# A chunk's eighth rows as a transfer of its own, and a fifth scale-and-shift on GpSimd, in a four-layer normalise-and-convolve kernel

### What does this kernel compute?

```python
def conv(x, W):                       # x is already normalised
    mask = (x >= 0).astype(x.dtype)
    att = mask.reshape(b, cin, 3, h // 3, 3, w // 3).mean(axis=(3, 5)).reshape(b, cin, 9)
    att = 9 * softmax(att, axis=2) - 1.0
    att = 1.0 + sigmoid(att).reshape(b, cin, 3, 3)
    wmod = W[None] * att[:, None]
    return conv2d_per_image(x, wmod, padding=1)

for W in (W0, W1, W2, W3):
    x = x + conv(group_norm(x, 8 groups, eps=1e-5), W)
```

### What was edited?

Every chunk's eighth rows go in one transfer to the next cells, on a semaphore of their own; it is issued in the next chunk's turn, after that chunk's wait for the ring and before its wait for the low part. A chunk's other rows remain two transfers. The high part of chunk c waits for the transfers of chunk c-4 and its edge, no longer for those of chunk c-3. TensorE's even half waits for both semaphores. Chunk 2 joins the chunks whose scale-and-shift runs on GpSimd.

```diff
-POOLED = (4, 6, 8, 10)
+POOLED = (2, 4, 6, 8, 10)
-MOVES = (4, 3, 3, 3)
-LAST = 2
+MOVES = 2
+EDGES = (1, 1, 1, 2)
+LAST = 1
...
+            def move_edge(c):
+                slot = c % SLOTS
+                done, cell = edge_moved[slot], CB * slot
+                sp.dma_start(ring[0:32, 0, cell + 1:cell + 1 + CB, :], stage[112:P, :, cell:cell + CB, :]).then_inc(done, 16)
+                if c == NC - 1:
+                    sp.dma_start(ring[0:32, 0, 0, :], zero_in).then_inc(done, 16)
+                    sp.dma_start(ring[32:64, 0, CELLS, :], zero_in).then_inc(last_moved, 16)
+                elif slot == SLOTS - 1:
+                    sp.dma_start(ring[0:32, 0, 0, :], stage[112:P, :, CELLS - 1, :]).then_inc(done, 16)
+
             def move(k, c, first=False):
-                done, slot = moved[c % SLOTS], CB * (c % SLOTS)
+                done, cell = moved[c % SLOTS], CB * (c % SLOTS)
+                here = slice(cell, cell + CB)
+                if not (first and c < SLOTS - 1):
+                    sp.wait_ge(even_step, thirds(NW * k + KK * (c - SLOTS) + KK - 1))
+                    sp.sem_inc(sp_passed, 1)
+                if not (first and c == 0):
+                    move_edge((c - 1) % NC)
                 sp.wait_ge(low_done, NC * k + c + 1)
                 sp.sem_inc(sp_passed, 1)
-                if not (first and c < SLOTS - 1):
-                    sp.wait_ge(even_step, thirds(NW * k + KK * (c - SLOTS) + KK - 1))
-                here = slice(slot, slot + CB)
                 sp.dma_start(ring[32:P, 0, here, :], stage[0:48, :, here, :]).then_inc(done, 16)
                 sp.dma_start(ring[:, 1, here, :], stage[48:112, :, here, :]).then_inc(done, 16)
-                if slot:
-                    sp.dma_start(ring[0:32, 0, here, :], stage[112:P, :, slot - 1:slot + CB - 1, :]).then_inc(done, 16)
-                else:
-                    sp.dma_start(ring[0:32, 0, 1:CB, :], stage[112:P, :, 0:CB - 1, :]).then_inc(done, 16)
-                    if c == 0:
-                        sp.dma_start(ring[0:32, 0, 0, :], zero_in).then_inc(done, 16)
-                    else:
-                        sp.dma_start(ring[0:32, 0, 0, :], stage[112:P, :, CELLS - 1, :]).then_inc(done, 16)
-                        sp.dma_start(ring[0:32, 0, CELLS, :], stage[112:P, :, CELLS - 1, :]).then_inc(last_moved, 16)
-                        sp.dma_start(ring[32:64, 0, CELLS, :], stage[0:C, :, 0, :]).then_inc(last_moved, 16)
-                if c == NC - 1:
-                    sp.dma_start(ring[0:32, 0, CELLS, :], stage[112:P, :, CELLS - 1, :]).then_inc(last_moved, 16)
-                    sp.dma_start(ring[32:64, 0, CELLS, :], zero_in).then_inc(last_moved, 16)
+                if c and not cell:
+                    sp.dma_start(ring[32:64, 0, CELLS, :], stage[0:C, :, 0, :]).then_inc(last_moved, 16)
...
# in normalise, ahead of the high part
-                if c >= 3:
-                    act.wait_ge(*moved_by(c - 3, k))
+                if c >= SLOTS:
+                    act.wait_ge(*moved_by(c - SLOTS, k))
+                    act.wait_ge(*edge_moved_by(c - SLOTS, k))
                 elif not first:
-                    act.wait_ge(*moved_by(c - 3 + NC, k - 1))
-                if c % SLOTS == SLOTS - 1 and not (first and c < SLOTS):
-                    act.wait_ge(last_moved, 16 * LAST * (TURNS * k + c // SLOTS))
+                    act.wait_ge(*moved_by(c - SLOTS + NC, k - 1))
+                    act.wait_ge(*edge_moved_by(c - SLOTS + NC, k - 1))
+                if c == 2 * SLOTS or c == 0 and not first:
+                    act.wait_ge(last_moved, 16 * LAST * (TURNS * k + c // SLOTS - 1))
...
# TensorE, ahead of the even half of a chunk
-                                    after = even_window // KK + 1
-                                    if 0 < after < SLOTS:
-                                        pe.wait_ge(moved[after], 16 * MOVES[after] * turns + 16 * MOVES[after])
+                                    even_c = even_window // KK
+                                    pe.wait_ge(edge_moved[even_c], 16 * EDGES[even_c] * turns + 16 * EDGES[even_c])
+                                    if even_c < SLOTS - 1:
+                                        pe.wait_ge(moved[even_c + 1], 16 * MOVES * turns + 16 * MOVES)
                                     else:
                                         pe.wait_ge(last_moved, 16 * LAST * turns + 16 * LAST)
```

More of the change, by code:

```diff
@@ L151, in build @@
         moved = [sem(f"moved{i}") for i in range(SLOTS)]
+        edge_moved = [sem(f"edge_moved{i}") for i in range(SLOTS)]
         last_moved = sem("last_moved")
@@ L187, in moved_by, with edge_moved_by @@
             turn, slot = divmod(c, SLOTS)
-            return moved[slot], 16 * MOVES[slot] * TURNS * k + 16 * MOVES[slot] * (turn + 1)
+            return moved[slot], 16 * MOVES * TURNS * k + 16 * MOVES * (turn + 1)
+        def edge_moved_by(c, k):
+            turn, slot = divmod(c, SLOTS)
+            return edge_moved[slot], 16 * EDGES[slot] * TURNS * k + 16 * EDGES[slot] * (turn + 1)
         def evacuated(k, c):
@@ L294, in _ @@
                     move(PHASES - 1, i + MOVE_AHEAD)
+                elif i + MOVE_AHEAD == NC:
+                    sp.wait_ge(even_step, thirds(NW * (PHASES - 1) + KK * (NC - SLOTS) + KK - 1))
+                    move_edge(NC - 1)
             for c in range(NC - STORE_AT, NC):
@@ L718, in _ @@
                             pe.wait_ge(banks_free, 2 * SLOTS * turns + 2 * c + 1)
-                            pe.wait_ge(moved[c], 16 * MOVES[c] * turns + 16 * MOVES[c])
+                            pe.wait_ge(moved[c], 16 * MOVES * turns + 16 * MOVES)
                             pe.sem_inc(pe_passed, 1)
```

### Where does the old version spend its time?

The page is one execution under the profiler, slowest core; times in us unless marked ns, Lnnn a source line. Parts: engine busy times, 40 slices in busy tenths (PEclk is TensorE's granted clock), DMA queues, the critical chain, the costliest instruction groups (busy, mean ns, idle before and its releaser), DMA issues.

```text
span 4517.3 us, 258705 instructions
## 1 busy us (share of the span) xinstructions
PE 3485.9 (77%) x111208; PEld 1838.6 (41%) x111208; DVE 3202.2 (71%) x5105; ACT 3249.3 (72%) x2390; POOL 3091.1 (68%) x2127
## 2 busy tenths in 40 slices
PE   4788668886778866788668886678866888668886
PEld 2444334443344433444334443344433444334443
DVE  8777577775677756777577775777757777487777
ACT  6888558884588855888558885688856788468875
POOL 4787557875578754788557785588745787457884
PEclk9999899998899988999989998999989999889999
DMA  7566985669856698566985669866697566976667
GB/s 251 142 159 162 307 249 150 160 159 296 254 149 159 158 303 251 146 159 162 310 250 148 165 163 309 242 150 162 174 310 229 149 158 176 308 232 154 162 186 247
DMA packets 316942, 921.39 MB, mean 204 GB/s; under 512 B 52256, under 2 KB 70816, under 8 KB 316704
## 3 DMA queue, kind: packets, MB, share of 16 engines
q1 hardware_dynamic: 316704, 919.40, 72.4%
HBM read 154.75 MB, written 150.99 MB: 68 GB/s over the span
## 4 chain that ended last, share of the span: by engine, by line
PE 39%; issue 21%; SPq 15%; DMA 10%; POOL 6%; DVE 5%; ACT 3%; POOLq 0%; DVEq 0%; ACTq 0%
PE ps L651 37%; DMA ring<-stage 10%; SPq L229 4%; SPq L233 3%; SPq L237 3%; DVE over L440 2%; POOL normed L591 2%; DVE image L402 2%; ACT dump L312 1%; SPq L228 1%; POOL stage L597 1%; SPq L231 1%; SPq L238 1%; POOL weights L584 1%; SPq L219 1%
## 5 line engine op out<-in xcount | busy, mean ns | idle before, releaser
L651 PE MATMUL ps<-ring,weights 64*32 64x512 f16 x110688 | 3407.1, 393 | 870.8 <-DMA ring<-stage 487.8
L597 POOL TENSOR_TENSOR stage<-normed,stage 128x1536 f16<-128x1536 f32 x768 | 2324.8, 3034 | 799.5 <-ACT stage L329 766.0
L651 PEld LDWEIGHTS ps<-ring,weights 64*32 64x32 f16 x110688 | 1758.1, 93 | 2427.3 <-issue 1743.7
L402 DVE SCALAR_TENSOR_TENSOR image<-ps,image 128x1024 f32<-128x1024 f32 (+1 forms) x1536 | 1435.0, 955 | 913.1 <-PE ps L651 898.0
L329 ACT ACTIVATE stage<-image,shift,scale 128x1536 f16<-128x1536 f32 x768 | 1289.7, 1684 | 906.9 <-DMA ring<-stage 885.8
L440 DVE TENSOR_SCALAR_CACHE_REDUCE over<-image,mean 128x2048 uint8<-128x2048 f32 x585 | 1370.9, 2343 | 11.5 <-DVE negmean L427 3.6
L312 ACT ACTIVATE dump<-image,center 128x3072 bf16<-128x3072 f32 x392 | 1111.9, 2837 | 60.6 <-issue 34.8
L319 ACT ACTIVATE normed<-image,shift,scale 128x1536 f32<-128x1536 f32 x512 | 850.9, 1662 | 220.6 <-POOL shift L558 170.9
L591 POOL TENSOR_SCALAR normed<-image,scale,shift 128x1536 f32<-128x1536 f32 x256 | 417.9, 1632 | 36.2 <-issue 36.1
L416 DVE TENSOR_REDUCE sums<-image 128x1 f32<-128x1536 f32 x205 | 351.8, 1746 | 21.5 <-issue 21.4
L584 POOL COPY weights<-wnext 128x128 f16<-128x128 f16 x384 | 106.1, 295 | 176.7 <-PE ps L651 161.1
(11 more groups left out here) (38 smaller groups left out, 534.9 us busy)
## 6 DMA issues: line engine op xcount, KB each, us to landing
ring<-stage SPq DMA_DIRECT2D x768, 386.0 KB, 4.3
ring<-stage SPq DMA_DIRECT2D x768, 289.5 KB, 4.0
image<-x_dram SPq DMA_DIRECT2D x192, 768.0 KB, 7.6
out_dram<-image SPq DMA_DIRECT2D x192, 768.0 KB, 7.4
ring<-stage SPq DMA_DIRECT2D x576, 96.5 KB, 4.3
ring<-stage SPq DMA_DIRECT2D x192, 72.4 KB, 4.0
ring<-stage SPq DMA_DIRECT2D x448, 24.1 KB, 2.8
ring<-zero_dram SPq DMA_DIRECT2D x128, 24.1 KB, 2.8
```

Of the source, the lines that this page charges most:

```text
L402: nc.vector.scalar_tensor_tensor(out=rows, in0=ps[:, bank + first:bank + end, :].rearrange("p j x -> p (j x)"), scalar=1.0 / WSCALE, in1=rows,
L597: nc.gpsimd.tensor_tensor(staged(1, c), by_third(normed[c % 2][:, :]), staged(0, c), ALU.subtract).then_inc(low_done, 1)
L651: yield nc.tensor.matmul(ps[32 * quad:32 * quad + 32, bank, :].rearrange("p (b w) -> p b w", w=TW), weights[half][HALF * half:HALF * half ...
```

### What were the times without the change?

| | before |
|---|---|
| device time, median of 3 runs (lowest to highest) | 4517.34 us (4513.06 to 4531.16) |
| the profiled execution's own time | 4519.07 us |
| its span in the trace | 4517.3 us |
| TensorE matmul busy | 3485.9 us (77%) |
| VectorE busy | 3202.2 us (71%) |
| ScalarE busy | 3249.3 us (72%) |
| GpSimd busy | 3091.1 us (68%) |
| DMA queue of the kernel, packets' time as a share of 16 engines' span | 72.4% |
| moved by that queue | 919.40 MB |
| chain that ended last, largest shares | PE 39%, issue 21%, sync queue 15%, DMA 10%, GpSimd 6% |

### Faster or slower?

Faster: a run takes 2.9% less time than it did.

The changed kernel takes 4389.06 us (median of 4 runs, 4380.77 to 4391.12) against 4517.37 us before: ratio 0.9707, 95% interval 0.9683 to 0.9732, about 128 us less.

A forecast was written before the change was run, and what follows sets the result against it. It took the matrix engine to be held up by its feed, a loop through ScalarE, GpSimd and transfers. Saving 1.8 us in each of 48 phases, about 85 us, gave 4432 us, 8 in 10 between 4340 and 4550.

The forecast's parts named there:

- the matrix engine was held up by its feed: Matrix engine at the main line: 487.8 of its 870.8 us of idle time ends with a staged-to-ring transfer.
- the gain comes from ScalarE refilling a stage slot a chunk earlier: Stage slots: ScalarE, waiting 885.8 us for transfers, is released up to a chunk earlier where the low part came last.
- after a late low part fewer issues remain: Sync queue: only two issues of about 0.6 us follow a late low part; the 1.4 us edge issue precedes the wait.
- the fifth scale-and-shift is covered by shorter waits of GpSimd: GpSimd before the change of weights: most of its 2.93 us wait for ScalarE should shrink, covering the added 1.63 us.
- The warning that GpSimd has no slack ahead of the change of weights: Other side: ScalarE comes no earlier, 1.63 us delays all 64 changes of weights, about 4600 us; slower given 0.24.
- phases with loads and stores change little: Phases with loads and stores: the DMA engines are full there, so little changes.
- The sum, 85 us from 48 quiet phases at 1.8 us: Phases without loads or stores: 1.8 us saved in each of 48, from 7.6 us of transfer waits a phase.

### Why the prediction had the side right and the main cause wrong

The main cause of the 128 us is the order of issues on the sync queue. The eighth rows of a chunk, whose data is ready a chunk earlier, used to be issued behind the wait for the next chunk's low part; now they go out ahead of it. At chunks 4 and 8, where the ring begins a new turn, this cut the row of issues behind the late low part from six (5.6 us) to three (2.8 us), and the last transfer landed 1.5 us sooner (5.44 instead of 6.94 us after the low part). In the 40 phases without loads and stores, called quiet below, the matrix engine's waits for transfers fell with it from 149.7 to 43.1 us. Putting these issues back behind the wait, with nothing else altered, cost 85 us (4474.26 against 4389.06 us); issuing only the two 24 KB transfers of chunks 4 and 8 early, in the kernel before, gained 112 us (4399.64 against 4511.31 us) without a transfer less. Without the fifth scale-and-shift, which works against it, the rest of the change gains 158 us. The parts do not add up exactly.

The prediction, point by point:

- That the matrix engine was held up by its feed was right. Its busy time stayed (3407.1 to 3403.8 us), and its wait for transfers fell from 487.8 to 328.4 us.
- That the gain comes from ScalarE refilling a stage slot a chunk earlier was wrong, and is the step of the prediction that failed. With the new transfers and the old, longer wait for the slots the kernel took 4389.94 us, no slower than the changed kernel. ScalarE then waited 696.5 us for transfers instead of 411.6 us. That wait was large in the profile, but ScalarE had time to spare: ahead of the late low parts of chunks 4 and 8 GpSimd never waited for it, in any of the 80 cases in the quiet phases before the change.
- That after a late low part fewer issues remain was right. It was named in passing and not sized, and it was read for an ordinary chunk, where one 1.4 us issue goes; the first chunks of a turn, where three go, were not looked at, though the chain of waits led through just these issues.
- That the fifth scale-and-shift is covered by shorter waits of GpSimd was wrong. By itself it made the kernel before 48 us slower (4560.45 us), and taken out of the changed kernel it brought 4354.37 us, so it cost about 35 us there (in the profiled executions 47.5 us in the quiet phases, less 16.7 us that it saved in the others). The matrix engine's wait for new weights grew from 150.9 to 182.4 us, and around that wait its granted clock fell to 1.2 GHz in 9 of the 40 quiet phases, in none without the fifth; matmul busy time was 3403.8 against 3379.5 us. The clock was in no term of the prediction. The warning that GpSimd has no slack ahead of the change of weights was right, at a third to a half of the 104 us that it would cost in full.
- That phases with loads and stores change little was wrong. They gave 82 of the 130 us in the profiled executions, with the DMA engines moving more in them (295 to 323 GB/s in the phases compared). Part is the order of issues: 24 us came back when it was undone, 41 us came with the two early transfers alone, and 16.7 us came with the fifth scale-and-shift, which takes an operation off ScalarE (added alone to the kernel before, it saved 16.5 us there). How the rest divides between fewer transfers and a queue that reaches its loads and stores earlier stays open. That the number of transfers can matter there was seen when one more per chunk cost 78 us in these phases and 6 us in the quiet ones.
- The sum, 85 us from 48 quiet phases at 1.8 us, was too small and put in the wrong place. Loads or stores are issued in three phases of each eight, not in two, so there are 40 quiet phases; they gave 48 us, or 95 us without the fifth scale-and-shift (2.4 us each). That the sum still came within 43 us of the measured time was in part luck: what it counted on brought nothing, what it named in passing brought most of the gain, and the cost that it took to be covered was 35 us.

### What carries over to other kernels?

Where an in-order queue waits for its latest input, issue ahead of that wait whatever does not need it, and look for the iteration with the longest row of issues behind the wait (here the wrap of a ring), not the ordinary one. A long wait in a profile is a price only if its engine, or one that it feeds, is late: before a change is built on it, see whether the consumer was then waiting too. Judge a bundle part by part: here one line of the change cost over a fifth of what the rest brought (35 of 158 us).

### What did the runs show of the hardware?

In the phases without loads and stores, the first two issues of a row on the sync queue took about 0.60 us each in the median, whatever their size (24 to 386 KB; single ones took up to 1.8 us). One directly behind the two large ones of a chunk (290 and 386 KB) took 1.38 us, and again whatever its size: 72 or 96 KB before the change, 24 KB after it. Before the change the 24 KB issue behind that took another 1.42 us, and the two after it 0.59 us each. So behind the large ones a small transfer is as dear as a large one, and ahead of them a 24 KB transfer took 0.59 us. Why was not tried.

The Trainium skill, page "Perfetto Trace Analysis", section 'What "DMA-bound" means', says that on a sequencer's track the profiled window of a DMA slice is descriptor generation, not data movement. These traces agree in that the length of an issue does not follow the bytes; that it depends on what was issued just before is this case's own finding.
